# Gathered rows turned on VectorE in squares of 32 by 32, and fills that wait for each of their two slots

## The diff under test

- A gather now fetches 32 batch rows of all four fields of a group (the four tables are joined in one, and GpSimd adds each field's offset to the ids once). There are still 40, with a clearing of `pause` between them.
- VectorE's `transpose` turns the gathered 128x256 tile in squares of 32 by 32 straight into `emb`. TensorE's turn, and ScalarE's two copies for such a group, are gone; the identity matrix too.
- The two units of a fill each wait for their own slot, where before the first matmul waited for both.
- The ten groups come in the order HHHGHGGHGG in place of HHHGHGHGGG, and the planner has new costs and steps; the gathers' pace comes from the products that VectorE has done ahead of the group's transpose. The piece of layer 1 that shares the turn bank may start once all H groups are out, where before it waited for all ten.

```diff
-KIND = "HHHGHGHGGG"
+KIND = "HHHGHGGHGG"
...
+LATER_HALF = 0.9
+TRANSPOSE = 1.0
...
-        if m == 2 and len(self.emb) < GROUPS:
+        if m == 2 and self.hot < HOT_GROUPS:
...
 GATHER_PACE = []
-for _j in range(BT * PER * len(COLD_AT)):
+for _j in range(GATHERS * COLD_GROUPS):
+    _before = PLAN.dve_done[:PLAN.done_before_turn[COLD_AT[_j // GATHERS]]]
     _time = START + GATHER_EVERY * _j - GATHER_BEHIND
-    _first = next(u for u in range(UNITS) if last_group(u) >= COLD_AT[_j // (BT * PER)])
-    GATHER_PACE.append(min(_first, len([t for t in PRODUCT_AT if t <= _time])))
+    GATHER_PACE.append(len([time for time, what in _before if what == "product" and time <= _time]))
...
+            nc.gpsimd.tensor_tensor(rows[:, :], first[:, 0:BASES], first[:, BASES:NUMBERS], ALU.add).then_inc(rows_ready, 1)
+            pool.wait_ge(rows_ready, 1)
+            for i in range(COLD_GROUPS):
+                for t in range(GATHERS):
+                    j = GATHERS * i + t
+                    if GATHER_PACE[j] and GATHER_PACE[j] != GATHER_PACE[j - 1]:
+                        pool.wait_ge(p_ready, GATHER_PACE[j])
+                    nc.gpsimd.indirect_dma_start(
+                        gathered[:, i, t, :], None, tables[i],
+                        bass.IndirectOffsetOnAxis(ap=rows[:, j:j + 1], axis=0),
+                    ).then_inc(gather_done[i], 16)
+                    done = nc.gpsimd.memset(pause[:, :], 0.0)
...
-            def turn(n):
-                i = COLD_AT.index(n)
...
-                pe.wait_ge(gather_done[i], 16 * PER * BT)
-                for t in range(BT):
-                    last = nc.tensor.matmul(turn_ps[:, P * t:P * (t + 1)], gathered[:, i, t, :], ident,
-                                            start=False, stop=True, skip_group_check=True)
-                last.then_inc(turned, 1)
...
                 if u >= T_RING:
 
-                    first._wait_ge(p_ready, u + 2 - T_RING)
+                    first._wait_ge(p_ready, u + 1 - T_RING)
+                    second._wait_ge(p_ready, u + 2 - T_RING)
...
+            def transpose(n):
+                i = COLD_AT.index(n)
+
+                done = nc.vector.transpose(emb[:, n, :], gathered[:, i, :, :].rearrange("p t f -> p (t f)"))
+                done._wait_ge(gather_done[i], 16 * GATHERS)
+                done.then_inc(cold_ready, 1)
```

More of the change, by code:

```diff
@@ L1 @@
+import itertools
 import math
@@ L43 @@
 COLD = tuple(f for f in range(FIELDS) if f not in SMALL)
+COLD_GROUPS = len(COLD_AT)
+TURN_ROWS = DIM
+GATHERS = ROWS // TURN_ROWS
 ORDER = [0] * FIELDS
@@ L160 @@
 WARM = 8
-PAUSE = 480
 QUARTERS = (0, 2, 1, 3)
@@ L174 @@
 START = 15
-FILL, FILL_HALVES, DRAIN, TURN, MATMUL, CHANGE = 2.5, 4.6, 2.35, 1.5, 1.0, 0.45
+LATER_HALF = 0.9
+PAUSE = 480
+TRANSPOSE = 1.0
+FILL, FILL_HALVES, DRAIN, MATMUL = 2.5, 4.6, 2.35, 1.0
 MATMUL_TO_OTHER, TO_MATMUL = 0.3, 0.45
@@ L180 @@
 LOOK_UP = 1.2
-LENGTHS = {"look_up": LOOK_UP, "turn": TURN, "drain_units": DRAIN, "fill_two": 0.0, "layer1": 0.0}
-ONE_HOT, ONE_HOT_ACT, PRODUCT, COPY, COPY2 = 1.95, 4.8, 2.75, 1.1, 1.6
+LENGTHS = {"look_up": LOOK_UP, "drain_units": DRAIN, "fill_two": 0.0, "layer1": 0.0}
+ONE_HOT, ONE_HOT_ACT, PRODUCT, COPY, COPY2 = 1.95, 5.2, 2.75, 1.1, 1.6
 def load_order():
     loads = [("first", 0, 4 * P * FIRST)]
+    pieces = [("weights", p, 4 * P * (PIECE_ENDS[p] - (PIECE_ENDS[p - 1] if p else 0))) for p in range(PIECES)]
     for g in range(HOT_GROUPS):
[L189 to L192, removed]
+        if g >= FIRST_GROUPS:
+            loads.append(pieces.pop(0))
         loads.append(("hot_ids", g, IDS_BYTES))
@@ L196, in load_order @@
             loads.append(("consts", 0, CONST_BYTES))
+    loads += pieces[:-2]
+    pieces = pieces[-2:]
     loads += [("dense", 0, 4 * DENSE * (ROWS + H1)),
-              ("weights", 2, 4 * P * (PIECE_ENDS[2] - PIECE_ENDS[1])), ("w1", 0, 4 * P * ZBLOCKS * H1),
-              ("weights", 3, 4 * P * (PIECE_ENDS[3] - PIECE_ENDS[2])), ("w2", 0, 4 * P * M1 * H2)]
-    return loads
-FIRST = BT * FIELDS + max(CHUNKS) + 1
+              pieces[0], ("w1", 0, 4 * P * ZBLOCKS * H1),
+              pieces[1], ("w2", 0, 4 * P * M1 * H2)]
+    return loads
+BASES = COLD_GROUPS * GATHERS
+NUMBERS = 2 * BASES
+FIRST = NUMBERS + max(CHUNKS) + 1
 LOADS = load_order()
@@ L220, in __init__ @@
         self.pe, self.dve, self.act = START, 0.0, 0.0
-        self.emb = []
+        self.emb = {}
+        self.hot = self.cold = 0
         self.one_hots = []
@@ L227, in __init__ @@
         self.product_at = []
+        self.dve_done = []
+        self.done_before_turn = {}
         self.z_at = {}
@@ L248, in next_one_hot, with cold_at, transpose @@
         return min((max(self.dve, ready) + ONE_HOT, "dve"), (max(self.act, ready) + ONE_HOT_ACT, "act"))
-    def one_hots_before(self, time, want=math.inf):
+    def cold_at(self):
+        return max(self.dve, self.gathered_at(self.cold)) + TRANSPOSE
+    def transpose(self):
+        n = COLD_AT[self.cold]
+        self.done_before_turn[n] = len(self.dve_done)
+        self.emb[n] = self.dve = self.cold_at()
+        self.order.append(("transpose", n))
+        self.cold += 1
+    def one_hots_before(self, time, want=math.inf):
+        while self.cold < COLD_GROUPS and (self.gathered_at(self.cold) <= self.dve or self.cold_at() <= time < math.inf):
+            made = self.next_one_hot() if len(self.one_hots) < min(CHUNK_AT[-1], want) else None
+            if made and made[0] + TRANSPOSE <= self.cold_at():
+                break
+            self.transpose()
         while len(self.one_hots) < min(CHUNK_AT[-1], want):
@@ L257, in one_hots_before @@
                 self.dve = made[0]
+                self.dve_done.append((self.dve, "one_hot"))
             else:
@@ L263, in gathered_at @@
     def gathered_at(self, i):
-        return START + GATHER_EVERY * (BT * PER * (i + 1) - 1) + GATHER_LANDS
+        return START + GATHER_EVERY * (GATHERS * (i + 1) - 1) + GATHER_LANDS
     def product(self, s):
@@ L270, in product @@
         self.product_at.append(self.dve)
+        self.dve_done.append((self.dve, "product"))
         return self.dve
@@ L279, in could_start @@
         out = []
-        n = len(self.emb)
-        if n < GROUPS and KIND[n] == "H":
-            g = HOT_AT.index(n)
+        if self.hot < HOT_GROUPS:
+            g = self.hot
             k = CHUNK_AT[g] + self.chunk
@@ L285, in could_start @@
             if made:
-                out.append((max(self.turn_free if n >= FIRST_GROUPS else 0, LANDS["table", g], made[0]), 1, ("look_up", g, self.chunk)))
-        elif n < GROUPS:
-            out.append((max(self.turn_free, self.gathered_at(COLD_AT.index(n))), 1, ("turn", n)))
+                out.append((max(self.turn_free if g >= FIRST_GROUPS else 0, LANDS["table", g], made[0]), 1, ("look_up", g, self.chunk)))
         u = self.unit
-        if u < UNITS and max(last_group(u), last_group(u + 1)) < n and len(self.undrained) < PROD_RING // 2:
-            out.append((max(self.slot_at(1), self.emb[last_group(u)], self.emb[last_group(u + 1)],
-                            LANDS["weights", PIECE_OF[u + 1]]), 0, ("fill_two", u)))
+        if u < UNITS and len(self.undrained) < PROD_RING // 2:
+            missing = [n for n in range(max(last_group(u), last_group(u + 1)) + 1) if n not in self.emb]
+            if not missing or missing == [COLD_AT[i] for i in (self.cold,) if i < COLD_GROUPS]:
+                ready = self.cold_at() if missing else max(self.emb[last_group(v)] for v in (u, u + 1))
+                out.append((max(self.slot_at(), self.slot_at(1) - LATER_HALF, ready, LANDS["weights", PIECE_OF[u + 1]]), 0, ("fill_two", u)))
         if self.undrained:
@@ L342, in take @@
                 self.group_out()
[L343 to L347, removed]
         elif kind == "fill_two":
             u = a[0]
+            if any(n not in self.emb for n in range(last_group(u + 1) + 1)):
+                self.transpose()
             length, second = (FILL, 0.0) if UNIT_LIST[u][0] == "quad" else (FILL_HALVES / 2, FILL_HALVES / 2)
-            self.one_hots_before(start + length)
-            self.pe = start + length
+            ahead = length / 2 if second == 0.0 else length
+            self.one_hots_before(start + ahead)
+            other_slot = self.slot_at(1) + TO_MATMUL
+            end = max(start + length, other_slot + length - ahead)
+            if second == 0.0:
+                end = max(start + length, other_slot + length - LATER_HALF)
             s = [self.slot("unit", u), self.slot("unit", u + 1)]
             self.order.append(("fill_two", s, u))
+            self.pe = max(start + length, end - LATER_HALF) if second == 0.0 else start + length
             self.product(s[0])
-            self.pe += second
+            self.pe = end if second == 0.0 else max(start + length, other_slot) + second
             self.undrained.append((u, self.product(s[1])))
@@ L384, in group_out @@
     def group_out(self):
```

(86 more changed lines are left out.)

## The computation

```python
e = jnp.stack([tbl_0[ids[:, 0]], ..., tbl_39[ids[:, 39]]], axis=1)      # 2048 x 40 x 32
vi = e[:, I, :]; vj = e[:, J, :]                                        # the 780 pairs i < j
z = jnp.einsum('bke,kef,bkf->bk', vi, W, vj)                            # W: 780 x 32 x 32
h = jnp.concatenate([z, dense_ctx], axis=1)                             # 796
h = jnp.maximum(h @ W_top1 + b_top1, 0.0)                               # 512
h = jnp.maximum(h @ W_top2 + b_top2, 0.0)                               # 256
y = h @ W_top3
```

## Where the time went without the edit

| what | value |
|---|---|
| time, median of 3 (range) | 123.65 us (123.31 to 123.81) |
| profiled execution: time | 123.31 us |
| profiled execution: span of its slowest core | 121.7 us |
| TensorE busy (matmuls) | 107.0 us, 88% |
| VectorE busy | 87.2 us, 72% |
| ScalarE busy | 46.9 us, 39% |
| GpSimd busy | 63.1 us, 52% |
| spans of the 8 cores | 120.4 to 121.7 us |

### Its profile

The page is one execution under the profiler, slowest core; times in us unless marked ns, Lnnn a source line. Parts: engine busy times, 40 slices in busy tenths (PEclk is TensorE's granted clock), DMA queues, the critical chain, the costliest instruction groups (busy, mean ns, idle before and its releaser), DMA issues.

```text
span 121.7 us, 2551 instructions; the slowest of 8 cores (120.4 to 121.7 us)
## 1 busy us (share of the span) xinstructions
PE 107.0 (88%) x1080; PEld 56.0 (46%) x1080; DVE 87.2 (72%) x82; ACT 46.9 (39%) x61; POOL 63.1 (52%) x84
## 2 busy tenths in 40 slices
PE   4958778766998969997799998888999999999993
PEld 3733232224553355441544343634345443588870
DVE  0049999999899999980598889999888977000110
ACT  4049295515999549997600020004200000300212
POOL 0598898891977889888887797700000000000000
PEclk9999999999999999999999999999999999999999
DMA  1799999999999996200000000000000000000000
GB/s 19 163 284 283 348 269 249 262 328 370 202 278 308 287 325 266 64 11 11 13 8 11 11 11 11 11 0 0 5 0 0 0 5 0 0 0 0 0 0 0
DMA packets 3917, 13.43 MB, mean 110 GB/s; under 512 B 1073, under 2 KB 1842, under 8 KB 3522
## 3 DMA queue, kind: packets, MB, share of 16 engines
q1 hardware_dynamic: 2624, 12.62, 34.0%
q0 software_dynamic: 1280, 0.66, 3.5%
q10 hardware_dynamic: 2, 0.00, 0.0%
HBM read 13.27 MB, written 0.00 MB: 109 GB/s over the span
## 4 chain that ended last, share of the span: by engine, by line
PE 55%; DVE 25%; ACT 10%; DMA 5%; issue 3%; SPq 0%; DVEq 0%
PE t_ps L613 19%; DVE one_hots L808 17%; PE z_ps L656 13%; DVE prod L825 8%; PE turn_bank L685 7%; PE t_ps L685 6%; DMA hot_idx<-hot_ids 5%; ACT one_hots L755 5%; ACT one_hots L751 4%; PE turn_bank L588 3%; PE t_ps L700 3%; PE turn_bank L603 2%; PE t_ps L706 1%; PE z_ps L665 1%; ACT h L776 0%
## 5 line engine op out<-in xcount | busy, mean ns | idle before, releaser
L825 DVE TENSOR_TENSOR prod<-t_ps,emb 128x1024 f32<-128x1024 f32 x50 | 58.8, 1218 | 9.1 <-PE t_ps L613 7.6
L551 POOL DMA_INDIRECT gathered<-tbl,first x40 | 41.5, 1037 | 14.8 <-issue 7.8
L613 PE MATMUL t_ps<-emb,w_sb 32*128 32x256 f32 (+1 forms) x400 | 31.3, 398 | 5.2 <-DVE prod L825 3.7
L808 DVE TENSOR_SCALAR one_hots<-hot_idx,first 128x1024 f32<-128x1024 int32 x29 | 27.5, 1019 | 6.2 <-DMA hot_idx<-hot_ids 6.2
L613 PEld LDWEIGHTS t_ps<-emb,w_sb 32*128 32x128 f32 (+1 forms) x400 | 20.5, 184 | 18.3 <-DVE prod L825 10.9
L656 PE MATMUL z_ps<-prod,consts_sb 128*32 128x512 f32 x192 | 25.2, 600 | 0.0
L556 POOL MEMSET pause<- 128x480 f32 x40 | 21.5, 537 | 0.0
L751 ACT ACTIVATE one_hots<-hot_idx,first 128x1024 f32<-128x1024 int32 x15 | 17.1, 1139 | 4.6 <-DMA hot_idx<-hot_ids 4.6
L588 PE MATMUL t_ps<-one_hots,table 128*32 128x256 f32 x192 | 13.7, 387 | 4.8 <-issue 2.6
L755 ACT ACTIVATE one_hots<-one_hots,first 128x1024 f32<-128x1024 f32 x15 | 17.3, 1150 | 0.5
L761 ACT COPY z<-z_ps 128x512 f32<-128x512 f32 (+1 forms) x4 | 2.1, 532 | 30.5 <-PE z_ps L656 28.5
(11 more groups left out here) (28 smaller groups left out, 36.6 us busy)
## 6 DMA issues: line engine op xcount, KB each, us to landing
hot_idx<-hot_ids SPq DMA_DIRECT2D x5, 512.0 KB, 6.1
w_sb<-w SPq DMA_DIRECT2D x1, 1792.0 KB
w_sb<-weights SPq DMA_DIRECT2D x1, 1664.0 KB
table<-hot_tables SPq DMA_DIRECT2D x3, 512.0 KB, 7.3
w_sb<-weights SPq DMA_DIRECT2D x1, 1536.0 KB
table<-hot_tables SPq DMA_DIRECT2D x2, 640.0 KB
w_sb<-weights SPq DMA_DIRECT2D x1, 896.0 KB
gathered<-tbl,first POOLq DMA_INDIRECT x40
```

Of the source, the lines that this page charges most:

```text
L551: nc.gpsimd.indirect_dma_start(gathered[:, i, t, DIM * q:DIM * (q + 1)], None, tables[ORDER[k]], bass.IndirectOffsetOnAxis(ap=idx[:, t, k: ...
L613: return nc.tensor.matmul(t_ps[:, s % T_RING, j, :], w_sb[rows, col:col + P], emb[rows, f // PER, :], start=True, stop=True)
L808: done = nc.vector.tensor_scalar(one_hots[:, k % HOT_RING, :, :].rearrange("p q b -> p (q b)"), hot_idx[:, g, :], row_number[:, c:c + 1], ...
L825: done = nc.vector.tensor_tensor(result, first, second.broadcast_to([P, 2, 2, ROWS]), ALU.mult)
```

## Timing with the edit

The edit saved 2.6% of the run time.

The changed kernel took 120.61 us (median of 4, 120.33 to 120.63) beside 123.73 us for the kernel before (123.31 to 124.17): a ratio of 0.9743, 95% interval 0.9706 to 0.9779, faster by 3.1 us. The profiled execution took 120.63 us, the span of its slowest core is 119.1 us, and the granted clock is 1.0 on all cores. In some executions the cores of one die show a lower granted clock and the time is longer; ratios leave these out.

The account below looks back on a forecast made before the run. TensorE was taken to bound the kernel nearly everywhere after the first 40 us, VectorE from 72 to 84.4 us. Minus 2.6, plus 0.8 and minus 0.8 summed to minus 2.6 us: 121.0 us, range 118.8 to 123.3 us.

Parts of the forecast that it names:

- five turns of 0.64 us: TensorE's turns in the chain of waits: 3.2 us for all five, four counted, so minus 2.6 us.
- minus 2.6 plus 0.8: Turns taken off TensorE, minus 2.6 us; five transposes added to VectorE, about half where it is the limit, plus 0.8 us.
- The three things that it sized together at minus 0.8 us: Separate slot waits starting one product (1.24 us) earlier, changed work order, one more free layer 1 quarter filling TensorE's gaps.
- The transposes were sized at 0.35 us: On VectorE: each 128x256 transpose estimated from a 1.02 us comparison, 1.75 us in all, plus 0.8 us counted.
- The strongest way to the other side: VectorE's in-order queue: late gathers stall a transpose and products behind; two 2 us stalls give about 125.0 us; slower 0.09.

## Afterwards

### Why the prediction was right in its number, and which steps of it were not

The forecast was 121.0 us, faster; 120.61 us were measured, against 123.73 us before.

The main cause of the gain is the one it named: TensorE sets the end, and five turns of 0.64 us went off it. With idle matmuls (products of zeros) of the same shape put back at the gathered groups, the changed kernel took 123.27 us, about 2.6 us more; the forecast gave minus 2.6 us for this. The second cause is the separate waits of a fill's two slots.

But 2.6 us is what the turns cost in the new order of work. In the order of before, moving them to VectorE gave less, as the starts of TensorE's 25 fills show. The table has the us from the start of one fill to the start of another, over the eight cores of each profiled execution; a core that waited longer for gathered rows stands in parentheses.

| kernel | 1st to 5th | 5th to 8th | 8th to 10th | 10th to 25th |
|---|---|---|---|---|
| before | 15.4 to 15.8 | 8.6 | 9.1 | 39.0 |
| VectorE's transposes alone, the first ahead of the products (the four cores that kept their clock) | 15.5 to 16.1 | 8.7 | 8.0 | 38.7 |
| separate waits alone | 15.4 to 15.8 | 8.6 | 8.4 | 39.0 |
| transposes and separate waits, order of before, idle matmuls between the first two fills | 15.5 to 16.1 | 8.7 | 6.5 | 39.3 to 39.5 |
| changed kernel | 15.1 to 15.6 | 7.4 (8.8) | 7.4 to 7.7 | 38.4 to 38.7 |
| changed kernel, turns put back as idle work | 15.3 to 15.5 | 8.3 (9.2, 9.4) | 8.0 | 39.5 to 39.6 |
| changed kernel, both slots waited for | 15.1 to 15.5 | 7.4 to 7.5 (8.4, 8.9) | 7.6 to 7.9 | 38.8 to 38.9 |

The transposes alone shortened one stretch by more than 0.3 us, the 8th to the 10th fill, where TensorE had made a turn of 0.64 us and then stood still for 0.67 us. From the first to the last fill they gave 1.0 to 1.2 us (70.9 to 71.4 us in place of 72.1 to 72.4 us), where the forecast had minus 2.6 plus 0.8, so 1.8 us. The three things that it sized together at minus 0.8 us, the separate waits, the new order and a freed quarter of layer 1, brought that stretch from there to 68.3 to 69.1 us on seven cores, about 2.5 us less, and to 70.2 us on the slowest, about 1 us less. The forecast was too large for the first part and too small for the second, so it is in part luck that the sum came within 0.4 us of the measured time.

So the term for the separate waits, the order and the freed quarter was mis-sized. The forecast gave them minus 0.8 us together, since the matmul idle time put down to products was only 3.7 us. The waits alone, put into the kernel before, gave 0.9 us (ratio 0.9925); the changed kernel without them took 122.57 us, about 1.5 us more. Whether the waits are worth more in the changed kernel is not shown. The slowest core counts there, and it had waited 1.38 us for gathered rows; from the first to the last fill the six cores without such a loss took 69.0 to 69.7 us, where seven cores of the changed kernel took 68.3 to 69.1 us, a difference of 0.7 us or so. The order of the changed kernel was also planned for separate waits.

The transposes were sized at 0.35 us and took 0.437 us. That this would cost 0.8 us on the path was argued and no run isolated it; in the changed kernel's chain of waits one of the five stands, with 0.45 us. 2.6 and 1.5 us are 4.1 us, and 3.1 us were measured; the two figures were taken each from the full change and overlap, so the difference is no price of the transposes.

The step that failed is that each term could be added to the others with the order of work left aside. Put into the kernel before without the new order, VectorE's turns did not give the 1.8 us of the sum (minus 2.6, plus 0.8): the kernel took 126.85 us, 2.8 us more than before. Its first transpose stood behind two products, TensorE waited for it for 3.86 us, and TensorE's granted clock was 0.76 from 26 to 36 us. With that transpose moved ahead of the products the wait was 2.07 us, and the time still 125.23 us: in one execution cores that kept their clock took about 119.6 us, those that lost it 122.3 to 123.9 us. The turn of before had kept TensorE at work in that place. With the separate waits as well, and idle matmuls in the hole alone, the clock stayed up on every core and the time fell from 124.61 to 121.69 us. The changed kernel has two looked-up pieces there instead; moved behind the next fill, they left a hole of 2.39 us on the slowest core, and the time rose to 122.43 us, of which about 0.8 us may be the pieces' new place and not the clock (16.0 to 16.4 us from the first to the fifth fill at full clock, in place of 15.1 to 15.6 us).

So the new order of work, which the forecast gave next to nothing, is what keeps the gain, above all by what it puts between the first two fills. The rest of it (the gathered group moved forward, two one-hots on ScalarE, the freed quarter of layer 1) accounts for the last step from 121.69 to 120.61 us, about 1.3 us by the ratios. The idle matmuls have no part in it, as the first stretch of the table is as long without them; the rest was not taken apart.

The strongest way to the other side was named in part: a transpose whose gathers land late holds up the products behind it on VectorE. In the kernel of 126.85 us it was TensorE that was held up, and by two products that stood ahead of the transpose, not by late gathers. Late gathers did show in the changed kernel, at the second gathered group and not at the third as the forecast had it. On the slowest core VectorE waited 2.07 us for them in one place, and the stretch from the 5th to the 8th fill took 8.80 us there and 7.43 us on each of the others. That core's span is 119.1 us and the next 118.3 us, so they cost this execution about 0.8 us and did not undo the gain.

### What to carry to other kernels

When work is taken off an engine, look at what stood around it: a step that cost 0.64 us also filled a hole, and without it the next fills ran at half the clock on some cores. Work that fills such a hole can be free: 0.64 us of idle matmuls there took 2.9 us off the time. When a step moves to another engine's queue, place it ahead of whatever it does not depend on, here before the products that were waiting there. A price found by putting one part back holds for the kernel that it was put into: the turns put back in the new order cost 2.6 us, and moving them to VectorE in the old order gave 1.0 to 1.2 us, on cores that kept their clock. With eight cores and the slowest one counted, a loss that strikes a core in six cases of ten (46 of 72 cores in the nine executions of the kernel that took 125.23 us) is paid every time, so read the clock and span of each core and not only of one.

### What the runs showed of the hardware that was not expected

TensorE stood still for 1.4 to 2.4 us (2.07 us on two cores compared, 2.39 and 1.40 us on two others, each after 0.80 us of idleness and a fill of 1.15 us) and its granted clock then fell from the 2.4 to the 1.2 GHz level on some cores and not on others with the same program and the same hole; the fill behind a hole of 2.07 us took 2.09 us on one core and 1.15 us on another. Where the holes there were 3.1 to 3.9 us long in the profiled execution, every core had a mean clock below 0.99 in all four executions; where they were at most 1.40 us, behind 0.71 us of idle matmuls, none had. The Trainium skill's page "TensorE: Matmul & The Clock Gate" (Part 1) says that an activity monitor halves the clock of an idle TensorE, and that the moment at which it looks is not tied to the program, so that one kernel behaves differently from run to run. The traces agree: in one execution four cores kept a clock of at least 0.999 and four had 0.972 to 0.986.

Those means over the whole span look harmless. But from the first to the fifth fill the core that kept its clock took 16.08 us and the one that lost it 18.89 us, with the same hole: 2.8 us, while the span's mean clock fell to 0.972 only.
